# Last output row in two halves of its nodes, with its recurrent cells and some waits reordered, in a four-layer graph network

### What is the reference?

```python
x = _layernorm(x + L0(x, adj, W))           # dinv * (adj + I) * dinv @ x @ W
x = _layernorm(x + L1(t, x, adj))           # 1 - 0.1 x - 0.01 * sum(x * (adj @ x))
x = _layernorm(x + L2(x, adj, W, b))        # h / (|h| + eps), h = relu((adj + I) @ x @ W.T + b)
x = _layernorm(x + L3(x, adj, adj, ...))

def L3(h, node_adj, edge_adj, ...):         # A: the matrix without its diagonal
    node_support = concat([(A > 0) @ h, (A < 0) @ h], axis=1)
    edge_output = gru_cell(node_support, h, ...)
    e_plus, e_minus = leaky_relu(concat([h_plus, h_minus]) @ a), leaky_relu(concat([h_minus, h_plus]) @ a)
    att = softmax(where(A > 0, e_plus, where(A < 0, e_minus, NEG_INF)), axis=1)
    edge_support = (att * A) @ (h @ W)
    node_output = gru_cell(edge_support, h, ...)
    return d_edge[:, None] * edge_output + d_node[:, None] * node_output
```

### What does the change do?

- Row 7 becomes two rows of `LAST_ROWS`: half 0 covers nodes 0 to 511 of the row, half 1 nodes 512 to 1023. A visit of a half covers two blocks' columns; its tile is four pieces of 128 source nodes by 512 nodes, fetched by two transfers whose runs in memory are 2 KB for each partition and piece (a whole tile's are 8 KB for each partition). There are 36 visits as before.
- Cells stand four visits apart; within a cell, the transposes move behind the sign products of their visit and the gates behind the plain products of the next one; ScalarE's copy of the transposed block and its second tanh move behind a sign of a later visit.
- The last cell has four groups instead of two parts of four. Its scores come before its turned sums, its edge gates before its transposes, and its four gate blocks have banks of their own. The last visit's fourth plain product comes behind its sign products.
- GpSimd clears the old feature columns in eight pieces, behind the diagonal fix of block (0, 0) instead of in front of it.
- In sweep 1, the block left of the diagonal comes at the end of its row, behind the kept blocks. Counting at the start of sweep 2, and one eviction in sweep 4, move behind or between other VectorE work.

```diff
-LAST_ROWS = [..., (7, (0, 1, 2, 3, 4, 5, 6, 7))]
-CELLS = [(p, 0, SB // P) for p in range(ROWS - 1)] + [(ROWS - 1, 0, G // 2), (ROWS - 1, G // 2, G)]
-CELL_AT = [5, 8, 11, 14, 17, 22, 29]
+LAST_ROWS = [..., (7, (0, 6, 2, 4), 0), (7, (6, 0, 2, 4), 1)]
+CELLS = [(p, (half or 0) * (G // 2), G if half != 0 else G // 2) for p, (_, _, half) in enumerate(LAST_ROWS)]
+CELL_AT = [5, 9, 13, 17, 21, 25, 29, 33]
...
-        late = 1 if r >= ROWS - 2 else r
+        late = 1 if r >= ROWS - 2 else max(r - 1, 0)
...
+                        for j in range(KK):
+                            sp.dma_start(tile_view(ring[:, s, :, :], vis)[:, j * KK:j * KK + KK, :],
+                                         adj[at + j].rearrange("p (k i) -> p k i", k=KK)
+                                         [:, :, vis.half * HALF:vis.half * HALF + HALF]).then_inc(loaded[s], 16)
...
+            def product_half(src, k_tile, into, first):
+                for kk in range(Q):
+                    h = kk % 2
+                    last = nc.tensor.matmul(into[h * D:h * D + D, :], X[:, k_tile + kk, D:2 * D], src[:, kk, :],
+                                            start=first and kk < 2, stop=False, skip_group_check=True)
+                return last
+            def product_half_signs(src, k_tile, into, first):
+                for kk in range(Q):
+                    last = nc.tensor.matmul(into[:, 0:HALF], H[:, k_tile + kk, :], src[:, kk, :],
+                                            start=first and kk == 0, stop=False, skip_group_check=True)
...
             for vis in IN_SWEEP[5]:
-                if vis.row == vis.col:
-                    fix(vis)
-                    if not cleared:
...
-                        nc.gpsimd.memset(X[:, :, 0:D], 0.0).then_inc(x0_cleared, 1)
+                fix(vis)
+                if (vis.row, vis.col) == (0, 0):
...
+                    for r in range(ROWS):
+                        nc.gpsimd.memset(X[:, tiles(r), 0:D], 0.0).then_inc(x0_cleared, 1)
...
                     for u, at in enumerate(CELL_AT):
-                        if done == at:
-                            cell_inputs(u)
+                        if done == at + 1:
+                            cell_gates(u)
...
                     for u, at in enumerate(CELL_AT):
                         if done == at + 1:
-                            cell_gates(u)
+                            cell_inputs(u)
...
-            cell_scores(ROWS - 1)
-            cell_scores(ROWS)
-            cell_inputs(ROWS - 1)
-            cell_gates(ROWS - 1)
-            cell_inputs(ROWS)
-            cell_gates(ROWS)
+            cell_scores(LAST_CELL)
+            pe.wait_ge(left_read, LAST_CELL)
+            pe.wait_ge(sp_made, len(SIGN_ROWS) - 1)
+            for g in range(CELLS[LAST_CELL][1], G):
+                edge_gates(LAST_CELL, g, gate_bank(LAST_CELL, g))
+            cell_inputs(LAST_CELL)
+            pe.wait_ge(et_copied, len(CELLS))
+            for g in range(CELLS[LAST_CELL][1], G):
+                rest_gates(g, gate_bank(LAST_CELL, g))
...
+                        for u, at in enumerate(CELL_AT):
+                            if (done, q) == (at + 1, 1):
+                                cell_turned(u)
+                            if (done, q) == (at + 2, 0):
+                                cell_tanh(u)
...
-            keep_counts(ROWS - 1)
+            def finish_counts():
+                keep_counts(ROWS - 1)
...
+                if vis.n == FIRST_OF[2]:
+                    finish_counts()
...
+                if ended == (4, 7):
+                    chain(4, 7, lambda: evict_alone(VISITS[ENDS[4, 7] + 1]))
```

More of the change, by code:

```diff
@@ L38 @@
 KEPT_FROM = 4
[L45 to L50, removed]
-CELLS = [(p, 0, SB // P) for p in range(ROWS - 1)] + [(ROWS - 1, 0, G // 2), (ROWS - 1, G // 2, G)]
-CELL_AT = [5, 8, 11, 14, 17, 22, 29]
+Visit = namedtuple("Visit", "n sweep row col kind layer half")
+LAST_ROWS = [(3, (2, 1, 3, 0), None), (0, (0,), None), (2, (2, 1, 0), None), (1, (1, 0), None),
+             (4, (0, 1, 2, 3, 4), None), (5, (0, 1, 2, 3, 4, 5), None), (6, (0, 1, 2, 3, 4, 5, 6), None),
+             (7, (0, 6, 2, 4), 0), (7, (6, 0, 2, 4), 1)]
+CELLS = [(p, (half or 0) * (G // 2), G if half != 0 else G // 2) for p, (_, _, half) in enumerate(LAST_ROWS)]
+LAST_CELL = len(CELLS) - 1
+CELL_AT = [5, 9, 13, 17, 21, 25, 29, 33]
 FIRST_ALONE = [(4, 6), (6, 7), (5, 7), (4, 7)]
@@ L61, in order_of_visits, with visit @@
     out = []
-    def visit(sweep, row, col, kind, layer=None):
-        out.append(Visit(len(out), sweep, row, col, kind, layer))
+    def visit(sweep, row, col, kind, layer=None, half=None):
+        out.append(Visit(len(out), sweep, row, col, kind, layer, half))
     for r in range(ROWS):
-        late = 1 if r >= ROWS - 2 else r
+        late = 1 if r >= ROWS - 2 else max(r - 1, 0)
         kept = range(min(r + 1, ROWS - 1), r - 1, -1) if r < ROWS - 2 else (r,)
@@ L110, in order_of_visits @@
             visit(4, r, c, "pair")
-    for r, cols in LAST_ROWS:
+    for r, cols, half in LAST_ROWS:
         for c in cols:
-            visit(5, r, c, "last", 3)
+            visit(5, r, c, "last" if half is None else "half", 3, half)
     return out
@@ L156, in kept_tiles, with diagonal_blocks @@
     return [(visit_at(1, r, col) * Q + q, r) for r in rows for q in range(Q)]
+def diagonal_blocks(v, q):
+    if v.half is not None:
+        return [(kk, kk * P) for kk in range(Q)] if (v.col, q) == (v.row - 1, Q // 2 + v.half) else []
+    return [(kk, (q * KK + kk) * P) for kk in range(KK)] if v.row == v.col else []
 def number_tiles():
@@ L192, in number_tiles @@
             free_from[s] = until[t]
-            fills[s] += 1
+            fills[s] += 1 if v.half is None else KK
             fill[t] = fills[s]
@@ L200, in number_tiles @@
                 act_no[t] = len(act_no) + 1
-            if v.row == v.col and v.layer in (2, 3):
+            if v.layer in (2, 3) and diagonal_blocks(v, q):
                 fix_no[t] = len(fix_no) + 1
@@ L247 @@
 SIGNS_IN_1 = ROWS * ROWS * Q
-SIGN_ROWS = [(4, r) for r in range(6, -1, -1)] + [(5, r) for r, _ in LAST_ROWS]
-EXTRA_AFTER = FIRST_OF[5] + len(LAST_ROWS[0][1]) - 1
+SIGN_ROWS = [(4, r) for r in range(6, -1, -1)] + [(5, p) for p in range(len(LAST_ROWS))]
+EXTRA_AFTER = FIRST_OF[5] + len(LAST_ROWS[0][1]) + len(LAST_ROWS[1][1]) - 1
 def build(nc, adj, x_in, diag_in, w0, w2t, b2, wg, wgt, a_gat, wihe, whhe, bihe, bhhe, wihn, whhn, bihn, bhhn, out):
@@ L347, in build, with tile_view, gate_bank, sums_home @@
         last_signs = (odd, tail)
[L348 to L353, removed]
+        neg_sums, neg_counts, neg_signs = even[:, 0:HALF], mid[:, HALF:SB], odd
+        turned_neg_cnt = even[:, 0:G]
+        def tile_view(buffer, vis):
+            if vis.half is None:
+                return buffer
+            return buffer.rearrange("p k i -> p (k i)").rearrange("p (k i) -> p k i", k=Q)
+        def gate_bank(u, g):
+            if u < LAST_CELL:
+                return mid[:, g % 2 * HALF:g % 2 * HALF + HALF]
+            return (tail[:, 0:HALF], tail[:, HALF:SB], even[:, HALF:SB], odd[:, HALF:SB])[g - CELLS[u][1]]
+        def sums_home(p):
+            return PT[:, LAST_ROWS[0 if p == LAST_CELL else p][0], :]
         loaded = [sem(f"loaded{s}") for s in range(SLOTS)]
@@ L470, in load @@
                     held[s] = t
-                    sp.dma_start(ring[:, s, :, :],
-                                 adj[(vis.row * ROWS + vis.col) * Q + q].rearrange("p (k i) -> p k i", k=KK))\
-                        .then_inc(loaded[s], 16)
+                    if vis.half is None:
+                        sp.dma_start(ring[:, s, :, :],
+                                     adj[(vis.row * ROWS + vis.col) * Q + q].rearrange("p (k i) -> p k i", k=KK))\
+                            .then_inc(loaded[s], 16)
+                    else:
+                        at = (vis.row * ROWS + vis.col) * Q + q * KK
+                        for j in range(KK):
+                            sp.dma_start(tile_view(ring[:, s, :, :], vis)[:, j * KK:j * KK + KK, :],
+                                         adj[at + j].rearrange("p (k i) -> p k i", k=KK)
+                                         [:, :, vis.half * HALF:vis.half * HALF + HALF]).then_inc(loaded[s], 16)
             for vis in VISITS[:EXTRA_AFTER + 1]:
@@ L585, in fix @@
                     t = vis.n * Q + q
+                    if t not in FIX_NO:
+                        continue
                     pool.wait_ge(loaded[SLOT[t]], 16 * FILL[t])
-                    for kk in range(KK):
-                        at = (q * KK + kk) * P
-                        sub = ring[:, SLOT[t], kk, at:at + P]
+                    for kk, at in diagonal_blocks(vis, q):
+                        sub = tile_view(ring[:, SLOT[t], :, :], vis)[:, kk, at:at + P]
                         if vis.layer == 2:
@@ L851, in cell_scores @@
                 r = LAST_ROWS[p][0]
[L852 to L854 removed]
```

(147 more changed lines are left out.)

34 lines of the change are left out of this document (19 added, 15 removed).

### Where does the old version spend its time?

The page is one execution under the profiler, slowest core; times in us unless marked ns, Lnnn a source line. Parts: engine busy times, 40 slices in busy tenths (PEclk is TensorE's granted clock), DMA queues, the critical chain, the costliest instruction groups (busy, mean ns, idle before and its releaser), DMA issues.

```text
span 2577.9 us, 24511 instructions
## 1 busy us (share of the span) xinstructions
PE 2328.8 (90%) x8914; PEld 955.1 (37%) x8914; DVE 1084.3 (42%) x1283; ACT 1579.2 (61%) x1194; POOL 104.5 (4%) x182
## 2 busy tenths in 40 slices
PE   2456886899999999999999999999999999999995
PEld 0112222233344443344444434444444434444332
DVE  7899988899531102220111033211210236553235
ACT  7777777777665573967674613444444466656762
POOL 1000000000100000000000031000000020000000
PEclk9967887899999999999999999999999999999997
DMA  9999999999998899999998789766766677868981
GB/s 402 420 421 422 421 409 382 402 421 409 411 420 331 313 364 371 421 414 360 332 330 329 262 351 354 268 235 243 250 239 239 225 304 285 311 227 324 386 328 48
DMA packets 127888, 862.35 MB, mean 335 GB/s; under 512 B 21920, under 2 KB 22080, under 8 KB 23312
## 3 DMA queue, kind: packets, MB, share of 16 engines
q1 hardware_dynamic: 126992, 859.89, 85.4%
q0 software_dynamic: 768, 0.82, 0.1%
HBM read 858.55 MB, written 2.10 MB: 334 GB/s over the span
## 4 chain that ended last, share of the span: by engine, by line
PE 75%; DMA 14%; DVE 5%; ACT 3%; issue 1%; SPq 0%; POOL 0%; DVEq 0%; ACTq 0%; POOLq 0%
PE odd L636 20%; PE even L636 19%; DMA ring<-in_adj_t 14%; PE even L628 11%; PE mid L628 6%; PE tail L673 6%; PE tail L628 5%; DVE ring L1142 4%; PE odd L673 2%; PE mid L889 2%; ACT signs L957 1%; PE odd L654 1%; ACT signs L967 1%; PE mid L666 1%; PE mid L887 1%
## 5 line engine op out<-in xcount | busy, mean ns | idle before, releaser
L957 ACT ACTIVATE signs<-ring 128x2048 f16<-128x2048 f32 x512 | 960.5, 1905 | 399.9 <-PE tail L673 186.4
L1142 DVE TENSOR_TENSOR ring<-ring 128x2048 f32<-128x2048 f32 (+3 forms) x317 | 615.8, 1943 | 66.9 <-DMA ring<-in_adj_t 44.0
L636 PE MATMUL odd<-ring,X 128*128 128x512 f32 x1216 | 526.4, 593 | 0.0
L967 ACT ACTIVATE signs<-ring 128x2048 f16<-128x2048 f32 x256 | 488.7, 1909 | 19.3 <-issue 0.7
L636 PE MATMUL even<-ring,X 128*128 128x512 f32 x1152 | 498.8, 593 | 0.0
L628 PE MATMUL even<-ring,X 128*64 128x512 f32 x1728 | 405.3, 612 | 7.0 <-ACT ring L984 3.6
L636 PEld LDWEIGHTS odd<-ring,X 128*128 128x128 f32 x1216 | 230.9, 191 | 286.1 <-issue 284.1
L636 PEld LDWEIGHTS even<-ring,X 128*128 128x128 f32 x1152 | 218.6, 191 | 270.9 <-issue 269.3
L654 PE MATMUL odd<-signs,ones_h 128*32 128x512 f16 x1024 | 122.4, 478 | 178.6 <-ACT signs L957 178.5
L628 PE MATMUL mid<-ring,X 128*64 128x512 f32 x896 | 216.3, 618 | 5.2 <-DVE ring L1142 2.9
L1142 DVE TENSOR_TENSOR ring<-odd,ring 64x512 f32<-64x512 f32 (+1 forms) x13 | 8.9, 688 | 501.6 <-PE odd L636 500.4
(11 more groups left out here) (168 smaller groups left out, 1111.4 us busy)
## 6 DMA issues: line engine op xcount, KB each, us to landing
ring<-in_adj_t SPq DMA_DIRECT2D x816, 1024.0 KB, 8.4
x_stage<-in_x SPq DMA_DIRECT2D x8, 256.0 KB, 8.9
out_y<-X SPq DMA_DIRECT2D x7, 256.0 KB, 9.0
out_y<-X SPq DMA_DIRECT2D x2, 128.0 KB, 2.0
x_stage<-in_bhhe POOLq DMA_DIRECT2D x1, 96.0 KB, 6.5
x_stage<-in_bhhn POOLq DMA_DIRECT2D x1, 96.0 KB, 7.5
ring<-in_bihe POOLq DMA_DIRECT2D x1, 64.0 KB, 6.2
ring<-in_bihn POOLq DMA_DIRECT2D x1, 64.0 KB, 7.1
```

The source lines that it names most:

```text
L636: last = nc.tensor.matmul(into[:, h * HALF:h * HALF + HALF], X[:, k_tile + kk, :], src[:, kk, h * HALF:h * HALF + HALF], start=first and k ...
L957: nc.scalar.activation(signs[:, (SIGN_NO[t] - 1) % SIGN_SLOTS, :, :], ring[:, SLOT[t], :, :], ACT.Sign)\
L967: nc.scalar.activation(signs[:, n % SIGN_SLOTS, :, :], ring[:, SLOT[t], :, :], ACT.Relu, scale=-1.0, accum_out=neg_seen[:, n:n + 1]).then_ ...
L1142: return do(*operands)
```

### How long did it take before?

| what | us |
|---|---|
| median of 3 runs | 2583.49 |
| lowest, highest | 2579.12, 2584.09 |
| the profiled execution's own time | 2579.69 |
| its span in the trace | 2577.9 |
| TensorE busy in matmuls | 2328.8 (90%) |
| ScalarE busy | 1579.2 (61%) |
| VectorE busy | 1084.3 (42%) |
| DMA queue of the tiles, share of 16 engines' span | 85.4% |

### What was expected?

TensorE was taken to set sweep 5's pace, with a tail of 46.4 us after its last sign product. Sum: 2583.5 - 14 - 9 - 2 - 1 + 2 = 2559.5 us; predicted 2559 us, between 2547 and 2573.

### Did it help?

Faster: a run takes 0.91% less time than it did.

| | before | after |
|---|---|---|
| median | 2583.79 us (4 runs, 2579.12 to 2586.19) | 2559.56 us (4 runs, 2557.23 to 2562.36) |
| ratio to before, 95% interval | | 0.9909 (0.9890 to 0.9927) |
| profiled execution, its span | 2579.69, 2577.9 us | 2562.36, 2560.6 us |

The change takes 24 us off by the medians. The two profiled executions differ by only 17 us of span, because the one of before was among its fastest and the one of after the slowest of its four. What the traces say of single stages is therefore set beside the medians throughout.

What follows compares the result with a forecast made beforehand.

Steps and rivals of the forecast that it cites:

- the main term: Sweep 5's end: four groups instead of eight in the tail, 20 us less; half cell between visits adds 6; net 14 less.
- the removed waits: Sweep 5, TensorE: transposes' waits for VectorE's softmax 9 us less, wait for GpSimd's fix of block (0, 0) 2 us less.
- the early sweeps: Reordering in sweeps 1, 2 and 4: 1 us less in all, either way by 4.
- the halves: Last row in sweep 5: 14 us less net from tail and moved half cell, 2 us more for half-row transfers.
- the transposes' waits: Sweep 5: transposes a whole visit after the scores, behind sign products, remove nearly all 10.0 us of waiting; counted as 9.
- the diagonal fix: Sweep 5: GpSimd's fix of block (0, 0) no longer behind a long clearing, 2 us of a 3.4 us wait saved.
- The short transfers: Half row's transfers in sweep 5: runs of 2 KB instead of 8 KB, with five slots only, 2 us more.
- The strongest way to a slower time: Last row: 2 KB runs make 32 half-row tiles wait for memory; some 2595 us at half rate; slower had chance 0.07.

### Why was the prediction right, and which of its terms were not?

The prediction was 2559 us, and 2559.56 us was measured. The mechanism of the main term was right. That the sum came out so close is luck: the removed waits gave 6.4 us less than was counted, the early sweeps 2.2 us more and the halves 2.3 us more by the medians, and the remaining 2 us are a difference between two sets of runs of the kernel before (2583.79 us beside the change, 2581.65 us beside the experiments).

**The main cause: the last row in two halves.** Before, the cell of the last row ran after the last product in two parts of four groups each; now only four groups are left for the end. With the last row put back whole, the tail's old order with it, and all else changed, the kernel took 2573.81 us (ratio to before 0.9968, against 0.9909 for the full change): some 14 of the 24 us. The prediction took 20 us from the tail, gave 6 us back for the half cell that moved between the visits, and 2 us for the shorter transfers: 12 us in all. The traces show 46.4 us of tail become 28.4, so 18.0, and 7.9 us more between the visits, so 10.1. No run tells the halves from the new order of the tail, which the prediction counted with them (the edge part of the gates is done early). The tail came out 2 us longer than forecast. Up to the softmax it took 8.5 us, as forecast. The transposes, gates and tanh took 11.2 us instead of 7.6, in part because the granted clock was 0.58 for the transposes and gates. The last arithmetic took 8.7 us instead of 10.0: the 10.0 us read from the trace before took in the final scaling of both parts, eight groups and not four. The stretch of the transposes and gates, as stretch, length, busy time of PE, PEld, DVE, ACT and POOL with the number of instructions, granted clock, DMA share and GB/s:

```profile
2538.30:2545.50 7.20, 6.48 (x12) 3.09 (x12) 2.07 (x3) 0.58 (x1) 0.00 (x0) 0.58 0.00 0
```

There, four of the cell's gate matmuls took 3.35 us, 0.84 us each; in a cell between visits two of them take 0.75 us.

**The step that failed: the transposes' waits, counted as 9 us, and the diagonal fix, 2 us.** Cells four visits apart, their stages placed later, and the clearing in pieces were together worth 4.6 us by the medians (2578.45 us with sweeps 1 to 4 changed alone, 2573.81 us with these as well) and 5.2 us between the traces of these two kernels. The waits themselves did go: 10.8 us for the transposes and 2.3 us for the gates became nothing. But 4.6 us of small waits for ScalarE's signs appeared in the kernel with the whole last row, and a gap of 3.6 us ahead of the first cell stayed. The matmuls behind that gap lost 4.3 us to the lower clock, and in two later cells the turned sums and the product behind the scores took 9.8 us each instead of 8.2. In the kernel before, the gap cost 1.7 us in this way, and one of the seven waits for the transposes 1.5 us. Removing a wait was taken for the gain, without asking which other engine had only just kept up, or what the clock would do.

**The wait put down to GpSimd was something else.** The trace before named GpSimd's diagonal fix for 3.4 us, and the prediction counted 2 us for moving the clearing out of its way. The gap stayed: 3.5 us, no engine named, and what it now held up were the first cell's scores, which read no tile. The flag tells whether the matrix has negative entries; TensorE reads it there and branches past an extra pass, and ScalarE, VectorE and SyncE do so in their own programs. With the flag and its branch removed from all four, the gap was gone, and from one sign product to the next 21.7 us became 13.3. That kernel took 2552.24 us (ratio 0.9898 against 0.9909); how much of the 8.5 us reaches the whole time stays open. In the trace before, the fix of a tile ended at 2089.04 us and the product began at 2089.73, so the fix was the last event that the profile could name; in the kernel with the same sweep 5 and only the earlier sweeps changed, a gap of 3.4 us stood there with no engine named. The Trainium skill, in Runtime: NRT & Kernel Launch, Instruction fetch mechanics, says that a taken branch to a target outside the prefetched pages stalls the engine until the target is fetched. The gap and its end with the branch agree, and so does the traffic: in all five traces with the flag a transfer of 16 KB on an instruction queue starts within 1.3 us of the start of the gap, and without the flag there is none at that place. No run took away the branch alone, so the share of the reading of the flag is not known.

**The early sweeps, put at 1 us, brought 3 to 4 us.** Changed alone they gave 2578.45 us against 2581.65 (ratio 0.9984, 0.9973 to 0.9994). The cause that the traces show is the counting at the start of sweep 2. It stood on VectorE ahead of an eviction, TensorE waited 2.25 us for it, and then ran sixteen matmuls at a granted clock of 0.55, for 6.53 us in place of 3.65. Moving it is worth 5.2 us at its place, in every kernel that has it, and the lead of 5.7 us behind it was still 5.3 us when the last sweep began, so the moved eviction in sweep 4 shows no gain of its own. The new order in sweep 1 may bring something or nothing: with the same order, the end of that sweep moved by 4.6 us from trace to trace.

**The short transfers, 2 us, are neither confirmed nor refuted.** With 8 KB runs in place of 2 KB and the same bytes, the ratio to before was 0.9906 against 0.9909, so 0.8 us less, and the medians 2556.33 and 2559.56 us, so 3.2 us less. The strongest way to a slower time, a last row that waits for memory, did not happen: TensorE was busy in matmuls for 102.0 of the 104.4 us of that stretch, and the DMA engines for 0.85 of it. The forecast of 2595 us for half the rate came with no working, and no run had half the rate. The Trainium skill, in DMA: Bandwidth & Descriptors, Specifications, puts the smallest transfer for full rate at 512 B; at 2 KB this case agrees in so far as TensorE was kept supplied, though the engines' share rose from 0.80 to 0.85.

### What carries over to other kernels?

Work that follows the last product has no other work beside it, and here it was the best place to cut: half of it, moved between the visits, cost 7.9 us there, and 18.0 us went from the end. Price a wait of TensorE with what follows it: here 2.25 us of waiting cost 5.2 us and 3.5 us cost 8.5, because the matmuls behind ran at the lower clock. Not every wait does this, so look at the matmuls behind each. And before counting a removed wait as gain, look which engine is next in line; if a gap has the same size whatever engine is named for it, suspect the program's own control flow.

### What did the runs show of the hardware?

Short gaps could bring TensorE's clock down. Windows of the changed kernel around the gap of 3.5 us, which lies between the first two (the third number from the end is the granted clock):

```profile
2087.20:2090.80 3.60, 3.57 (x18) 1.43 (x16) 0.00 (x0) 0.98 (x1) 2.10 (x5) 1.00 0.98 394
2094.30:2099.70 5.40, 5.40 (x26) 5.18 (x26) 3.11 (x9) 4.29 (x3) 1.73 (x4) 0.50 0.36 147
2099.70:2108.90 9.20, 9.20 (x34) 2.71 (x34) 4.09 (x10) 2.46 (x3) 0.00 (x0) 0.76 0.48 182
2108.90:2129.00 20.10, 20.10 (x90) 9.89 (x89) 4.84 (x7) 8.33 (x5) 0.28 (x1) 1.00 0.88 335
```

After 3.5 us of standing still the granted clock was 0.50 (1.2 GHz) for the scores and the turned sums, although TensorE was busy throughout, and it came back to 1.00 (2.4 GHz) within the product behind them. The Trainium skill, in TensorE: Matmul & The Clock Gate, Part 1, names these two levels and says that idling throttles the array and sustained work releases it; the trace agrees.

Less was enough in the last row of the changed kernel. Behind two waits for signs, 1.1 us together, the scores and the turned sums ran at a granted clock of 0.68 and the product behind them at 0.76; the three took 3.3 us more than at full clock. But in the kernel before, a wait of 1.98 us ahead of the transposes was followed by sign products at their full speed:

```profile
2113.61 1.09 PE L875 MATMUL mid<-ident,ring 128*128 128x128 f32 x8 [1.98 <-DVE ring L1142]
2114.54 3.62 PE L673 MATMUL odd<-signs,ring 128*128 128x512 f16 x16
```

So the length of a gap alone did not decide it.

The same code gave stages of different length from trace to trace. Sweep 5 of before took 482.8 us up to the last sign product in one trace and 487.0 us in the kernel whose earlier sweeps alone were changed. Single stages of one trace each are therefore good to some 4 us, and only what returns in every trace (the tail of 46.4 us three times, the 4.6 us at the start of sweep 2 five times) can be read to less.
